# A two-layer graph transformer in one launch: edge tiles paired in the degree count, loads and fills on other queues, one operation for the side sum

## The chip, the cores and the metric

The kernel runs as one program on one core of a Trainium2 chip. The metric is the device time in microseconds (us) of one execution, as the median of several runs. The profile is that of one execution; its times are us from the start of the span unless marked ns. TensorE does the matrix products, VectorE and ScalarE the element-wise work, GpSimd the gathers, and SyncE issues transfers; each engine also has a queue of its own for the transfers that it issues.

## The reference, cut to what matters

There are N = 3125 nodes with D = 256 features and 50,000 edges, sorted by destination. Two layers follow each other. In each, the rows are normalized, a graph convolution and a mixer work on them side by side, their sum is added to the rows, and a mixture of experts (the two best of 8, then of 16) is added after another normalization.

```
xn = layernorm(x)
# layer 0, graph part: 64 edge features beside 256 node features
out_deg = segment_sum(ones, src)                 # how often a node is a source
feat_n  = xn * max(out_deg, 1) ** -0.5
agg     = segment_sum(concat(feat_n[src], edge_attr), dst)
x = x + relu(agg @ W * max(in_deg, 1) ** -0.5 + b) + mixer0(xn)
x = x + experts0(layernorm(x))                   # top 2 of 8, gated
# layer 1, graph part
xn  = layernorm(x)
nb  = segment_sum(edge_weight * xn[src], dst)
out = xn @ W1.T + b1 + (nb + nb * xn) @ W2.T + b2
out = where(out >= 0, out, 0.2 * out);  out = out / norm(out)
x = x + out + mixer1(xn)
x = layernorm_affine(x + experts1(x))            # top 2 of 16
```

The first mixer begins with a logarithmic map of xn, which scales each row by a function of its norm.

## The kernel before, in words

Nodes lie in NT = 25 tiles of 128 rows (NG = 5 groups of GT = 5), and X holds the current rows in on-chip memory from the first load to the end. The kernel is a chain of blocks: within a block each engine has a program of its own, held together by semaphores; at the end of a block all engines meet. `Memory` objects hold buffers and semaphores, and when one is released, its semaphores are cleared behind a barrier.

**Preparation** (`Edges.build`, lines 391 to 628). The edges lie in ET = 392 tiles of 128. To count how often a node is a source, each source index is split into a low digit (64 values) and a high digit (50 values). VectorE makes a one-hot tile of each digit for HB = 14 edge tiles at a time (`one_hot`, L474, two operations), and TensorE sums products of them: 28 rounds, each of 14 products of 64 by 50 columns in bf16 (`add_up`, L611), two buffers in turn, all accumulated in `p_digit`. The wait `summed` on VectorE holds a one-hot pair back until the products that read its buffer two rounds before are done.

```
for h in range(HB):
    mm = pe.matmul(p_digit[0:LOW, 0:HIGH], is_low[k][...][:, :, h],
                   is_high[k][...][:, :, h], start=False, stop=...)
```

Before round 2 VectorE works out and checks the spans of the sorted edges (L482 to L495), whose total TensorE then forms. Beside the rounds VectorE takes the statistics of the node rows (`bn_stats`, L507, four tiles in each of the rounds 4 to 10), waits in round 12 for a square root by ScalarE (L519, the root is L581), and writes the normalized rows XN, two tiles a round (L523). ScalarE's program first waits for the node rows, then issues ten fill transfers (`clear_sums` at L170, six, and `clear_unused` at L176, four, which set sums and unused rows in main memory to a constant), then makes the root, then squares the 25 tiles of XN into `sumsq`. After the last round the counts are copied (L532), two small products turn digits into nodes (L628), ScalarE makes a root, VectorE the reciprocal, and the rows of the graph's table are XN times that factor: 15 tiles by VectorE (L542) and 10 by ScalarE, stored group by group by SyncE. VectorE then works out the row factor of the mixer (a series of small steps, to L570). GpSimd's gathers from the table (L769) begin once it is stored.

**First channel product** (`qkv_channels`). SyncE asks for its weights as the first thing in the block (L876). VectorE scales five tiles of XN by the row factor (L887), TensorE turns (L918) and multiplies them (L928). Then come the mixer and `graph_rows`, where SyncE loads five groups of sums and the rest turns them into new rows.

**Routing** (`Routing.build`, once in each layer). `start_loads` (L154) is a block that only has ScalarE issue transfers (L162). In both layers such a block loads the router's weights and another one the experts' up weights (8 pieces of 1386 KB in the first layer, 4 of 2048 KB in the second). In the routing block VectorE forms mean and root (L2362 to L2373) and the normalized tiles, SyncE stores them (L2350) and then asks for the down weights (L2356), TensorE turns them and forms logits, turns those back (L2507), VectorE takes them (L2385), and works out two choices for each row, their gates and places in lists. GpSimd writes small index tiles and two large ones, `lanes` and `places` (L2341 to L2343).

**Side stage** (`neighbour_rows`, L2039 to L2209): the graph part of the second layer, in six spans of 5, 5, 5, 5, 3 and 2 tiles. For each span TensorE multiplies (L2202, L2205), after ScalarE has copied the turned tiles (L2081); VectorE adds the bias (L2140), forms the slope (L2143), and stages a later group (L2133); ScalarE squares, VectorE forms the inverse norms; then ScalarE multiplies each tile by its inverse norm (`scale`, L2097), GpSimd adds the result to X for the first four spans (L2123) and VectorE for the last two (L2162), and VectorE takes statistics of the new rows (L2164), two spans behind.

The sections changed stand in the functions printed here.

## Time and profile before

| what | us |
|---|---|
| median of 3 runs (2548.01 to 2553.57) | 2551.37 |
| the profiled execution | 2557.09 |
| its span | 2555.4 |
| TensorE busy | 1992.9 (78%) |
| VectorE busy | 1253.3 (49%) |
| GpSimd busy | 1075.6 (42%) |
| ScalarE busy | 623.6 (24%) |

Its stages on the timeline, to the microsecond:

| stage | from | to |
|---|---|---|
| preparation | 0 | 100 |
| first channel product | 100 | 281 |
| mixer | 281 | 737 |
| graph rows | 740 | 797 |
| first routing | 803 | 872 |
| first experts | 872 | 1322 |
| second layer to the sums | 1322 | 2056 |
| side stage | 2056 | 2140 |
| second routing | 2145 | 2218 |
| second experts and end | 2218 | 2555 |

A row of a timeline reads: start, duration, engine, line, operation, result and operands, how many of them stand together, and in brackets the idle time of the engine before it and what ended that. The clock line of the page gives, for 40 equal slices, the granted clock of TensorE in tenths of full speed.

### The profile page before, as it was taken

To read this page: it belongs to the slowest core of one execution; us is meant where nothing else is said; L and a number is where in the kernel's file an instruction comes from. 1 tells how busy PE (TensorE), PEld (TensorE's weight loads), DVE (VectorE), ACT (ScalarE), POOL (GpSimd) and SP (SyncE) were. 2 spreads that over 40 slices of the span, in tenths; PEclk is the share of its full clock that TensorE was granted. 3 is DMA by queue.
4 is the path that set the end of the run, shared out by engine and by line. 5 is a ranking of instruction groups with operands and counts; after the bars stand their busy time and mean duration, and the time that the engine had idled before them with its cause. 6 is when DMAs were issued, how large, how long until landed. Compare 5 with 4: busy or idle time off the path is not lost. (4 is left out here: it accounts for less than half of the span.)

```text
span 2555.4 us, 34439 instructions
## 1 busy us (share of the span) xinstructions
PE 1992.9 (78%) x10490; PEld 1624.8 (64%) x10491; DVE 1253.3 (49%) x3116; ACT 623.6 (24%) x1378; POOL 1075.6 (42%) x1069
## 2 busy tenths in 40 slices
PE   6488786886657499999957777779888864499985
PEld 6355565665545399999953566557766653288874
DVE  7422376666645544444457456414433345433336
ACT  1212233332243021112114111112221124133334
POOL 0356566666611122222211556556666402045542
PEclk9988888988978599999989889889999987599997
DMA  5434444444424311110134223323333234411214
GB/s 189 130 111 118 124 122 120 126 127 126 124 77 194 143 33 34 35 33 32 32 98 150 88 86 97 92 85 98 101 99 97 72 109 176 181 59 61 65 42 157
DMA packets 175984, 258.56 MB, mean 101 GB/s; under 512 B 74097, under 2 KB 139341, under 8 KB 173444
## 3 DMA queue, kind: packets, MB, share of 16 engines
q0 software_dynamic: 49344, 131.89, 17.8%
q1 hardware_dynamic: 106876, 86.73, 10.7%
q10 hardware_dynamic: 19656, 38.68, 4.2%
q8 instruction: 45, 0.74, 0.1%
q14 instruction: 63, 0.52, 0.1%
HBM read 203.27 MB, written 56.86 MB: 102 GB/s over the span
## 5 line engine op out<-in xcount | busy, mean ns | idle before, releaser
L769 POOL DMA_INDIRECT agg_message<-table,edges_src x784 | 773.0, 986 | 628.7 <-issue 227.9
L824 PE MATMUL agg_partial<-agg_message,agg_onehot 128*128 128x321 f32 (+1 forms) x1568 | 438.2, 433 | 40.9 <-DMA agg_message<-table,edges_src 14.2
L824 PEld LDWEIGHTS agg_partial<-agg_message,agg_onehot 128*128 128x128 f32 x1568 | 318.3, 205 | 148.5 <-issue 63.9
L2619 PEld LDWEIGHTS ex_p_h<-ex_xT,ex_own_up 128*128 128x128 f32 (+1 forms) x2464 | 281.2, 192 | 2.7 <-issue 1.4
L2619 PE MATMUL ex_p_h<-ex_xT,ex_own_up 128*128 128x128 f32 (+1 forms) x2464 | 282.0, 276 | 1.0 <-DVE ex_xT L2670 1.0
L2674 DVE COPY ex_own_up<-moe_up 128x1280 f32 x114 | 100.6, 883 | 168.5 <-PE ex_p_h L2619 167.7
L2578 POOL DMA_INDIRECT ex_x<-moe_in,route_token_at x58 | 57.6, 992 | 279.1 <-PE ex_p_x L2609 233.3
L834 ACT COPY agg_span<-agg_partial 128x321 f32<-128x321 f32 (+1 forms) x112 | 44.9, 401 | 414.4 <-PE agg_partial L827 171.8
L2744 POOL DMA_INDIRECT ex_x<-moe_in,route_token_at x66 | 64.7, 980 | 169.8 <-PE ex_p_x L2775 90.2
L2788 PEld LDWEIGHTS ex_p_h<-ex_xT,ex_own_up 128*128 128x128 f32 x1024 | 118.8, 195 | 12.2 <-issue 10.3
L2788 PE MATMUL ex_p_h<-ex_xT,ex_own_up 128*128 128x128 f32 x1024 | 123.5, 280 | 3.2 <-ACT ex_xT L2812 0.9
L800 DVE TENSOR_SCALAR agg_onehot<-edges_node,edges_rel,edges_weight 128x128 f32<-128x128 f32 x392 | 106.1, 359 | 36.6 <-remote 20.5
L2797 PE MATMUL ex_p_y<-moe_down,ex_hT 128*128 x512 | 117.5, 382 | 2.8 <-DVE ex_hT L2839 1.5
L2815 ACT COPY ex_own_up<-moe_up 128x1024 f32 x66 | 67.4, 1044 | 213.5 <-PE ex_p_h L2788 168.1
L2005 PE MATMUL ff_p_h<-ff_xT,layer_w 128*128 128x320 f32 x320 | 100.0, 467 | 24.8 <-ACT ff_hT L1951 12.8
L2662 ACT ACTIVATE ex_gate_h<-ex_p_h 128x640 f32<-128x640 f32 x56 | 39.5, 705 | 315.2 <-PE ex_p_h L2619 315.2
L2839 DVE TENSOR_SCALAR ex_hT<-ex_p_h,ex_up_b 128x128 f32<-128x128 f32 x256 | 70.7, 344 | 91.0 <-PE ex_p_h L2788 89.3
L2021 PE MATMUL ff_p_y<-layer_w,ff_hT 128*128 128x256 f32 x400 | 98.9, 403 | 12.9 <-ACT ff_hT L1951 10.1
L1207 PE MATMUL mix_p_mix<-mix_r_w,mix_prodT 128*128 128x256 f32 x200 | 65.9, 487 | 54.8 <-ACT mix_prodT L1156 42.6
L2797 PEld LDWEIGHTS ex_p_y<-moe_down,ex_hT 128*128 128x128 f32 x512 | 94.6, 190 | 18.1 <-issue 6.5
L2005 PEld LDWEIGHTS ff_p_h<-ff_xT,layer_w 128*128 128x128 f32 x320 | 64.6, 205 | 55.7 <-issue 19.5
L2021 PEld LDWEIGHTS ff_p_y<-layer_w,ff_hT 128*128 128x128 f32 x400 | 79.7, 204 | 25.8 <-ACT ff_hT L1951 10.5
(565 smaller groups left out, 3332.7 us busy)
## 6 DMA issues: line engine op xcount, KB each, us to landing
agg_message<-table,edges_src POOLq DMA_INDIRECT x784
agg_message<-in_edge_rows SPq DMA_DIRECT2D x56, 224.0 KB
moe_up<-in_f_w ACTq DMA_DIRECT2D x8, 1386.0 KB
sums<-agg_span SPq DMA_DIRECT2D x56, 160.5 KB
moe_up<-in_f_w ACTq DMA_DIRECT2D x4, 2048.0 KB
moe_down<-in_f_w SPq DMA_DIRECT2D x4, 2048.0 KB
sums<-agg_span SPq DMA_DIRECT2D x56, 128.0 KB
moe_down<-in_f_w SPq DMA_DIRECT2D x8, 768.0 KB
```

The source lines that it names most:

```text
L769: pool.indirect_dma_start(out=to[:, k * w:k * w + D], out_offset=None, in_=self.table, in_offset=bass.IndirectOffsetOnAxis(ap=self.edges.s ...
L800: ins = dve.tensor_scalar(hot[:, k * P:(k + 1) * P], e.node[:, :], e.rel[:, t:t + 1], e.weight[:, t:t + 1], ALU.is_equal, ALU.mult)
L824: mm = pe.matmul(to, hot[:, k * P:(k + 1) * P], msg[:, k * w:(k + 1) * w], start=(k == 0), stop=(g == 0 and k == GE - 1))
L1207: mm = pe.matmul(p_mix[:, 0:D], prodT[:, q * P:(q + 1) * P], r_w[:, q * D:(q + 1) * D], start=(q == 0), stop=(q == 3))
L2005: mm = pe.matmul(p_h[q % 2][:, s * 512:s * 512 + GH], w1_[:, c * FF + q * P:c * FF + (q + 1) * P], xT[:, c * GN + s * GH:c * GN + (s + 1) ...
L2021: mm = pe.matmul(p_y[n % 2][:, 0:D], hT[:, q * GN + n * P:q * GN + (n + 1) * P], w2_[:, q * D:(q + 1) * D], start=(q == 0), stop=(q == M - 1))
L2619: return pe.matmul(to, own_up[:, o:o + n], xT[:, k * D + c * P:k * D + (c + 1) * P], start=(c == 0), stop=(c == 1))
L2674: dve.tensor_copy(own_up[:, a:b], at(up, e * U0 + a, b - a)).then_inc(up_copied, 1)
L2788: mm = pe.matmul(p_h[k][:, q * P:(q + 1) * P], own_up[k][:, c * H1 + q * P:c * H1 + (q + 1) * P], xT[:, k * D + c * P:k * D + (c + 1) * P] ...
L2797: mm = pe.matmul(p_y[k][:, 0:D], hT[k][:, q * P:(q + 1) * P], at(down, ex[k] * (HQ * D) + q * D, D), start=(q == 0), stop=(q == HQ - 1))
L2815: act.copy(own_up[k][:, :], at(up, expert(act, r, k) * (2 * H1), 2 * H1)).then_inc(up_copied, 1)
L2839: ins = dve.tensor_scalar(hT[k][:, q * P:(q + 1) * P], p_h[k][:, q * P:(q + 1) * P], at(up_b, ex[k] * HQ + q, 1), 0.0, ALU.add, ALU.max)
```

## The change

In the preparation, a product takes two edge tiles: 7 products a round of 128 by 100 columns (two tiles' digits beside each other, read with a step of seven elements), of whose result only the two diagonal blocks count. Four small products instead of two turn digits into nodes. The rows of the table are made straight from X (subtract the mean, multiply by one factor that holds both roots; ScalarE does it with a scale and a bias), so XN is not made there, nor are the squares: `sumsq` follows from the variance. The statistics move to the rounds 8 to 16, three tiles each, the root to 17 to 21. The span checks and the total stand behind the scaling of the table. The fills go from ScalarE's queue to SyncE's, behind the node rows and the weights of the channel product, which are asked for there and no longer in `qkv_channels`.

`graph_rows` asks for the first layer's up weights on SyncE, after the second group of sums has landed; their buffer is held from the start of the kernel, and two earlier buffers lie inside it. The blocks of `start_loads` are gone: the router's weights are loaded by ScalarE in the routing block, and the second layer's up weights by SyncE behind the stores of that block. The two large index tiles are now copies by VectorE of one small one of GpSimd; in the first layer they stand behind the waits for the last turned tile and for the stores. The gates have buffers for the whole kernel. Two more `Memory` objects are released.

In the side stage one VectorE operation for each tile multiplies by the inverse norm and adds to X; ScalarE's multiplications and GpSimd's additions are gone, and a span is finished one span later and no longer two.

Functions that nothing calls any more (`layer_norm`, `combine`, `start_loads`) are taken out. The core of the diff:

```diff
 class Edges, sync
             load_nodes(sp, x, X, tail_cleared, x_loaded)
+            to, of, landed = later
+            sp.dma_start(to, of).then_inc(landed, 16)
+            sp.wait_ge(x_loaded, 32)
+            for sums, cleared in self.fills:
+                clear_sums(sp, const, sums, cleared)
+            rows, cleared = self.unused
+            for r in rows:
+                clear_unused(sp, const, r, cleared)
 class Edges, vector
+            for j in range(2, ET // HB):
+                dve.wait_ge(summed, j - 1)
+                one_hot(j, j % 2)
+                if j == 8:
+                    dve.wait_ge(x_loaded, 32)
+                if 8 <= j < 17:
+                    for i in range(3 * (j - 8), min(3 * (j - 7), NT)):
+                        c.did(dve.bn_stats(stats[:, i * 6:(i + 1) * 6], tile(X, i)))
+                if j == 17:
...
+                if j == 19:
+                    dve.wait_ge(root_ready, 1)
+                    c.step(dve.reciprocal(rstd[:, :], dev[:, :]))
+                    refine(c, rstd, var_eps, dev)
+                if j == 21:
...
+            dve.wait_ge(summed, ET // HB)
+            dve.tensor_copy(by_digit[:, :], p_digit[:, 0:2 * HIGH]).then_inc(split, 1)
...
+            c.step(tt(share[:, :], share[:, :], rstd[:, :], ALU.mult))
+            c.step(stt(out=shift[:, :], in0=mean[:, :], scalar=-1.0, in1=share[:, :], op0=ALU.mult, op1=ALU.mult))
+            dve.sem_inc(norm_ready, 1)
+            for i in range(by_dve * GT):
+                ts(tile(ready_rows, i), tile(X, i), mean[:, i:i + 1], share[:, i:i + 1], ALU.subtract, ALU.mult)\
+                    .then_inc(scaled[0], 1)
             dve.wait_ge(based, 1)
...
 class Edges, scalar
-            act.wait_ge(self.nodes[2], 32)
-            for sums, cleared in self.fills:
-                clear_sums(act, const, sums, cleared)
...
-                act.activation(square[:, :], XN[:, i * D:(i + 1) * D], ACT.Square, accum_out=sumsq[:, i:i + 1]).then_inc(squared, 1)
...
+                act.activation(ready_rows[:, i * D:(i + 1) * D], X[:, i * D:(i + 1) * D], ACT.Identity,
+                               bias=shift[:, i:i + 1], scale=share[:, i:i + 1]).then_inc(scaled[1], 1)
 class Edges, tensor
-                for h in range(HB):
-                    mm = pe.matmul(p_digit[0:LOW, 0:HIGH], is_low[k][:, :].rearrange("p (n t) -> p n t", t=HB)[:, :, h],
...
+                for h in range(HB // 2):
+                    low_2, high_2 = (b[k][:, :].rearrange("p (m h) -> p m h", h=HB // 2)[:, :, h] for b in (is_low, is_high))
+                    mm = pe.matmul(p_digit[:, 0:2 * HIGH], low_2, high_2, start=False, stop=(last and h == HB // 2 - 1))
 qkv_channels
-            sp.dma_start(weight[:, :], w).then_inc(loaded, 16)
...
-                    dve.tensor_scalar(rows[:, t * D:(t + 1) * D], XN[:, i * D:(i + 1) * D],
-                                      scale[:, i:i + 1], None, ALU.mult).then_inc(scaled, 1)
+                    dve.tensor_scalar(rows[:, t * D:(t + 1) * D], X[:, i * D:(i + 1) * D], mean[:, i:i + 1],
+                                      scale[:, i:i + 1], ALU.subtract, ALU.mult).then_inc(scaled, 1)
 graph_rows, sync
+            parts, landed = behind
+            sp.wait_ge(loaded[1], 16)
+            for to, of in parts:
+                sp.dma_start(to, of).then_inc(landed, 16)
 neighbour_rows, vector
-                if s < len(spans) - 2:
-                    dve.wait_ge(added, s + 1)
...
+                for i in range(*spans[s]):
+                    x = X[:, i * D:(i + 1) * D]
+                    c.did(stt(out=x, in0=acc[:, i * D:(i + 1) * D], scalar=inv[:, i:i + 1], in1=x, op0=ALU.mult, op1=ALU.add))
+                c.settle()
 Routing, gpsimd
-            for to, size in ((lanes, P), (places, tj)):
-                pool.iota(to[:, :], pattern=[[1, size], [0, HT]], base=0, channel_multiplier=0,
-                          allow_small_or_imprecise_dtypes=True).then_inc(numbered_c, 1)
 Routing, sync
-            parts, landed = behind
-            if parts:
-                sp.wait_ge(stored, NG * 16)
-            for to, of in parts:
+            sp.wait_ge(stored, NG * 16)
+            for to, of, landed in behind:
                 sp.dma_start(to, of).then_inc(landed, 16)
 Routing, vector
+            dve.wait_ge(made_c, 4)
+            if down_too:
+                dve.wait_ge(turning, NP)
+                dve.wait_ge(stored, NG * 16)
+            for to, n in ((lanes, P), (places, tj)):
+                c.did(dve.tensor_copy(by_tile(to[:, :]), upto[:, 0:n].unsqueeze(2).to_broadcast([P, n, HT])))
             dve.wait_ge(back, NP)
...
 Routing, scalar
+            act.dma_start(weight[:, :], w_in).then_inc(loaded, 16)
+            if bias is not None:
+                act.dma_start(bias_row[:, :], row(bias)).then_inc(loaded, 16)
```

## Rows read from the trace of the kernel before

**Rows 1.** The page, part 2: clock digits of the 40 slices (63.9 us each)

```profile
PEclk9988888988978599999989889889999987599997
```

**Rows 2.** Timeline, 0 to 108 us: start, us, engine, line, operation, count, idle before

```profile
12.42 0.20 DVE L482 COPY edgelist_base<-edgelist_p_base 128x56 f32<-128x56 f32 x1
...
16.06 0.16 DVE L495 TENSOR_TENSOR edgelist_count<-edgelist_count,edgelist_more 128x1 f32<-128x1 f32 x1
...
18.53 16.93 ACTq L170 DMA_DIRECT2D sums<-const_zero  x6
...
22.41 1.40 DVE L507 BATCH_NORM_STATS2 edgelist_stats<-main_X 128x6 f32<-128x256 f32 x4
...
44.12 0.32 DVE L519 RECIPROCAL edgelist_rstd<-edgelist_dev 128x25 f32<-128x25 f32 x1 [6.91 <-ACT edgelist_dev L581]
...
45.35 0.63 DVE L474 TENSOR_TENSOR edgelist_is_low<-edgelist_digit,edgelist_low 128x896 bf16<-128x896 bf16 x1
...
46.32 0.73 DVE L523 TENSOR_SCALAR layer_XN<-main_X,edgelist_mean,edgelist_rstd 128x256 f32<-128x256 f32 x2
...
46.46 24.92 PE L611 MATMUL edgelist_p_digit<-edgelist_is_high,edgelist_is_low 128*64 128x50 bf16 x210 [7.33 <-DVE edgelist_is_high L474]
...
71.49 0.20 DVE L532 COPY edgelist_by_digit<-edgelist_p_digit 64x50 f32<-64x50 f32 x1 [1.58 <-PE edgelist_p_digit L611]
...
72.19 0.60 PE L628 MATMUL edgelist_p_degree<-edgelist_by_digit,edgelist_upper 64*128 64x25 f32 x2
...
74.86 4.03 DVE L542 TENSOR_SCALAR layer_YT<-layer_XN,edgelist_norm_out 128x256 f32<-128x256 f32 x15
...
86.64 0.19 DVE L570 TENSOR_TENSOR mapping_scale<-edgelist_poly,edgelist_inv 128x25 f32<-128x25 f32 x1
...
88.84 1.13 POOL L769 DMA_INDIRECT agg_message<-table,edges_src  x1 [82.61 <-DMA table<-layer_YT]
...
100.47 0.35 DVE L887 TENSOR_SCALAR qkv_rows<-layer_XN,mapping_scale 128x256 f32<-128x256 f32 x1 [13.65 <-PEq L95]
...
104.97 3.12 PE L918 MATMUL qkv_p_turn<-const_ident,qkv_rows 128*128 128x128 f32 x10 [32.18 <-DMA qkv_weight<-in_m_qkv]
```

**Rows 3.** Timeline of TensorE, 104 to 125 us

```profile
108.55 7.41 PE L928 MATMUL qkv_p_out<-qkv_turned,qkv_weight 128*128 128x320 f32 x16 [0.46 <-ACT qkv_turned L944]
...
119.58 4.47 PE L928 MATMUL qkv_p_out<-qkv_turned,qkv_weight 128*128 128x320 f32 x16
```

**Rows 4.** Timeline, 867 to 876 us

```profile
866.64 2.91 PE L2528 MATMUL route0r_p_t<-route0r_XN 128*128 128x112 bf16 x13
```

**Rows 5.** Timeline of the first routing, VectorE and TensorE, 795 to 848 us

```profile
803.54 0.15 DVE L2362 TENSOR_SCALAR route0r_big<-const_valid 128x1 f32<-128x1 f32 x1 [6.53 <-PEq L157]
...
830.50 0.64 PE L2507 MATMUL route0r_p_back<-const_ident,route0r_logitT 8*128 8x8 f32 x3
...
839.01 0.37 DVE L2385 COPY route_logit<-route0r_p_back 128x200 f32<-128x200 f32 x1 [24.56 <-DMA moe_in<-route0r_XN]
...
841.01 2.15 DVE L2394 TENSOR_SCALAR route0r_pick<-route0r_pick 128x25 f32<-128x25 f32 x1
```

**Rows 6.** DMA view, 797 to 880 us: rate in 40 equal parts of the stretch

```profile
GB/s 0 143 422 428 428 419 428 401 444 395 453 399 450 399 427 288 377 383 347 47 60 326 426 426 426 420 420 420 107 0 0 0 4 0 0 0 0 63 63 0
```

**Rows 7.** Timeline of the side stage, 2053 to 2145 us

```profile
2105.79 1.13 PE L2205 MATMUL side_p_o<-layer_gw,side_uT 128*128 128x256 f32 x4 [2.87 <-ACT side_uT L2081]
...
2117.26 1.13 PE L2205 MATMUL side_p_o<-layer_gw,side_uT 128*128 128x256 f32 x4 [1.47 <-ACT side_uT L2081]
...
2127.58 0.67 DVE L2140 TENSOR_TENSOR side_acc<-side_p_o,side_gb 128x512 f32<-128x512 f32 x1
```

**Rows 8.** Timeline of the second routing, 2141 to 2222 us

```profile
2144.95 0.15 DVE L2362 TENSOR_SCALAR route1r_big<-const_valid 128x1 f32<-128x1 f32 x1 [4.67 <-PEq L157]
...
2145.83 3.63 DVE L2370 TENSOR_SCALAR route_mean<-route_mean 128x25 f32<-128x25 f32 x1
...
2149.74 1.82 DVE L2373 TENSOR_SCALAR route1r_var<-route1r_var 128x25 f32<-128x25 f32 x1
```

More of the change, by code:

```diff
@@ L151, in _ @@
                 pool.wait_ge(built, 9)
-def start_loads(nc, pieces, loaded):
-    with nc.Block() as block:
-        @block.scalar
-        def _(act):
-            for to, of in pieces:
-                act.dma_start(to, of).then_inc(loaded, 16)
 def clear_sums(eng, const, sums, cleared):
@@ L467, in _ @@
             c.step(dve.tensor_copy(high[:, :], high_i[:, :]))
-            c.did(dve.memset(upper[:, 0:LOW], 0.0))
-            c.did(dve.tensor_copy(upper[:, LOW:P], const.ident[0:LOW, 0:LOW]))
+            c.step(dve.memset(chosen[:, :], 0.0))
+            for t in range(2):
+                c.did(dve.tensor_copy(chosen[:, t * 3 * LOW + LOW:t * 3 * LOW + 2 * LOW],
+                                      const.ident[:, :].rearrange("p (n t) -> p n t", t=2)[:, :, t]))
             dve.memset(blank[:, :], 0.0).then_inc(hot, 1)
@@ new lines, in _ @@
+            dve.wait_ge(summed, ET // HB)
+            dve.tensor_copy(by_digit[:, :], p_digit[:, 0:2 * HIGH]).then_inc(split, 1)
+            dve.wait_ge(joined, 1)
+            c.step(dve.tensor_copy(degree[:, :], p_degree[:, 0:NT]))
+            c.step(dve.tensor_scalar(degree[:, :], degree[:, :], 1.0, None, ALU.max))
+            dve.sem_inc(root, 1)
+            dve.wait_ge(rooted, 1)
+            c.step(dve.reciprocal(share[:, :], root_of[:, :]))
+            refine(c, share, degree, root_of)
@@ L733, with __init__ @@
 class EdgeSums:
-    def __init__(self, nc, ctx, tag, edges, table, sums, cleared, width, weighted, edge_rows=None):
+    def __init__(self, nc, ctx, tag, edges, table, sums, cleared, width, weighted, edge_rows=None, onehot=None):
         m = Memory(nc, ctx, tag)
@@ L2219, in __init__ @@
         self.tiles = -(-((2 * N + ne * (P - 1)) // P) // 2) * 2
[L2220 removed]
+        self.gate = gate
         self.mean, self.rstd = m.sb("mean", [P, NT]), m.sb("rstd", [P, NT])
@@ L2226, in __init__, with route @@
         self.loaded = m.sem("loaded")
-    def start_weights(self, nc, w, bias):
-        start_loads(nc, [(self.weight[:, :], w)] + ([] if bias is None else [(self.bias_row[:, :], row(bias))]), self.loaded)
-    def route(self, nc, const, X, bias, table, measured=None, behind=((), None)):
+    def route(self, nc, const, X, w, bias, table, measured=None, behind=()):
         with ExitStack() as ctx:
-            self.build(nc, Memory(nc, ctx, f"{self.tag}r"), ctx, const, X, bias, table, measured, behind)
+            self.build(nc, Memory(nc, ctx, f"{self.tag}r"), ctx, const, X, w, bias, table, measured, behind)
     def gates(self, dve, c, asked, exped, biased):
@@ L3076, in build @@
         row_stats = m.sb("row_stats", [P, NT * 6])
+        gates = [m.sb(f"gates{k}", [P, NT]) for k in range(2)]
         graph = ctx.enter_context(ExitStack())
```

422 lines of the change are left out of this document (78 added, 344 removed).

## The prediction, made before the changed kernel ran

> **What bounds the kernel now.** The chain that ended last reaches back only through the final stage, so the stages have to be read one by one: the slices of the page first, for the clock [rows 1], then the timeline of each stage that the diff touches, looking for idle time that every engine shares. Four places show it.
>
> *Preparation (0 to 105).* VectorE builds one-hot tiles, TensorE multiplies them, and the last product releases the count copy at 71.49; the row scaling, the table stores and the first gather at 88.84 hang on that [rows 2]. In the middle, VectorE waits 6.91 us and TensorE 7.33 us for one square root on ScalarE, which stands behind ten fill transfers issued from 18.53 on. At the end, TensorE's first transpose waits for the weights that are only requested when its block begins: it starts at 104.97, though the first row tile begins at 100.47.
>
> *First routing.* Its block begins 6.53 us after the last VectorE work of the stage before, because two weight blocks stand between; then VectorE waits for the stores of the normalized rows until 839.01, although the last logit product is issued at 830.50 and takes 0.64 [rows 5]. The up weights pass through the same transfers: these ran at over 400 GB/s for most of that stretch [rows 6]. One small VectorE operation takes 2.15 us while GpSimd writes its large iotas.
>
> *Side stage.* TensorE waits 2.87 and 1.47 us for ScalarE's copies, which stand behind scaling work, and the last bias addition starts at 2127.58, with 12.7 us still to come until 2140.28 [rows 7]; that end is 2144.95 less 4.67 [rows 8].
>
> *Second routing.* 4.67 us of idle time ahead of the block, then two tiny operations at 3.63 and 1.82 us beside the iotas [rows 8].
>
> **The change, part by part.**
>
> *Rounds of the count.* There are 28 rounds: two one-hot operations and 14 products of 64 by 50 columns before, 7 of 128 by 100 after. A one-hot pair costs VectorE 0.97 us (45.35 to 46.32). 210 products took 24.92 us, 0.118 each, so 1.65 per round [rows 2]. No row shows 128 by 100. The lower bound is that a product costs what it costs now, 0.118; the upper that it doubles, 0.236. The nearest row is the bf16 product of 128 by 112 columns in the first routing: 13 span 2.91 us, 0.21 from start to start [rows 4]. It ran at the lower clock level (slice 14 of the page has a clock digit of 5 [rows 1]). So did the preparation: the slices print a 9 there, but the same 16 matmuls took 7.41 us at 108.55 and 4.47 at 119.58 [rows 3], so the clock rose only in between. For 100 columns I take 0.19, 1.33 per round.
>
> By that: the first two pairs end at 12.42 before [rows 2], so begin at 10.5; with a larger constant to clear, at 10.9. Products start at 12.0. The pair of round 8 waits for the products of round 6: 12.0 + 7 x 1.33 = 21.3. The node rows are there by 18.5 (the fills began on that wait), so no wait for them. Rounds 8 to 16 carry three statistics each at 0.33 (four take 1.40 [rows 2]): eight of 0.97 + 0.99 and one of 1.3, to 38.3. Round 17 with seven small steps 2.2, round 18 1.0, round 19 with reciprocal and refinement 2.2 (44.12 to 45.35), round 20 1.0, round 21 1.4. The square root is no longer behind transfers, so the 6.91 is gone. Round 21's products start at 45.5; seven rounds of 1.33 end at 54.8. Before: 71.49. **16.7 earlier.** At 0.118 VectorE paces all rounds and it is 50.0, at 0.236 it is 59.4.
>
> Given back on the path: two more pairs of degree matmuls, 0.60 each with overlap, 0.8; two more VectorE steps at 0.22, 0.4; the first five table rows from raw rows take 0.33 instead of 0.26 a tile (15 in 4.03 against two in 0.73), 0.4. **Net 15.1.** The normalized copy of the rows (25 tiles) and ScalarE's squares vanish from beside the rounds; that is already in the sum.
>
> The Trainium skill bears on the product's price. Its page TensorE: Matmul & The Clock Gate, in Back-to-back issue gap, lets a cold product stream N columns in N/1.2 ns; that would be an estimated 83 ns here and 93 ns for the row of 112 columns, where the trace has 210. By the page the sum would be 4.8 better.
>
> *Moved behind the table.* The span checks (12.42 to 16.06 before) and the stray total now follow the scaling on VectorE, with the row factor after them. That made VectorE finish at 86.64; now it is some 5.5 us later relative to the scaling. The gather that begins at 88.84 and its drain hold the block until about 100 (next block's first tile 100.47), so 13 us of cover remain 7. If it went, each us would be one us of path.
>
> *Fills.* All ten transfers leave ScalarE's queue for SyncE's, behind three edge loads, two row loads and the qkv weights, ahead of the five table stores. Issued from 18.5, they held ScalarE until 42.5; the table stores come at about 60. Nothing waits behind them until then: 0.
>
> *qkv weights.* Loaded before the fills. TensorE can start with the first row tile, 100.47 + 0.35 + 0.2: **3.9**.
>
> *Up weights, first layer.* Eight transfers, 8 x 2772 columns x 128 x 4 bytes = 11.4 MB, move from ScalarE's own block to SyncE in the graph stage, behind all five loads of the sums. At 400 GB/s [rows 6] they take 28 us of a stage that has 50 left. The two blocks go: 6.53 idle becomes about 1.0, **5.5**. The stores find free transfers, so the logits are taken 0.1 after 831.1: **7.8**. GpSimd's two large iotas become two VectorE copies between the normalizing and the last logits, where VectorE waited 24.56 us: 0, and the 2.15 falls to 0.2: **2.0**. Router weights are now requested at the block's start; the first transpose needs two normalized tiles some 3.6 us later, enough for a small load. Without that cover, up to 1 us each.
>
> *Side sum.* ScalarE's 25 scalings and GpSimd's four additions become 25 VectorE operations of 0.33 to 0.40. The copies for TensorE no longer stand behind scalings and VectorE is not slowed by GpSimd: TensorE gains 2.5 + 1.5. The fourth bias addition then starts at about 2108.5, 2.4 before its 2110.85, and from there VectorE is the pace. An addition takes 0.67 for two tiles [rows 7], so 1.5 for five, 0.95 for three, and the slope step after it the same; a sum and its statistics 0.33 + 0.35 a tile; a scale chain 1.4 (reciprocal and refinement alone 1.2 [rows 2]). In order: addition and slope of five tiles 3.0, chain 1.3, sums of five 3.4, addition and slope of three 1.9, chain 1.5, sums of five 3.4. So the last addition starts at 2123 instead of 2127.6; after it come addition and slope of two 1.3, chain 1.4, sums of three 2.1, chain 1.4, sums of two 1.4, that is 7.6 instead of 12.7. 4.6 + 5.1 less 0.5 for waits in between: **9.2**; 5 if VectorE's new work sits on the path twice, 11 with no wait at all.
>
> *Second routing.* One block's wait falls from 4.67 to 1.1: **3.6**. No large iotas: 3.63 + 1.82 becomes 0.3: **5.3**. The up weights go behind the stores, with the down weights 16.8 MB, 40 us at 420 GB/s [rows 6]; behind stores that end some 15 us into a stage of over 60 they are in before the experts start.
>
> *Two more semaphore releases* with a barrier each: no row shows one alone. Between 0 and the 4.67 that a whole block with its loads cost [rows 8]; nearer the lower end, since nothing is loaded: 0.45 each, **-0.9**.
>
> Sum: 15.1 + 3.9 + 15.3 + 9.2 + 8.9 - 0.9 = 51.5. The profiled execution took 2557.09 (span 2555.4), 5.7 over the median of the runs shown, 2551.37. From the median: 2500.
>
> **The rivals.**
>
> *VectorE paces every round* (products at up to 0.13): 4.8 better, **2495**. For it: 114 columns in 0.118 now. Against it: 0.21 for 112 streamed columns, also read with gaps between elements. The page named above would have it so. 0.2.
>
> *No gain per product pair* (0.236): 4.6 worse, **2504**. For it: load and stream would both double. Against: 128-column loads in the 0.21. 0.15.
>
> *Part of the routing or side gain is given back*: router weights late in both routings (2), VectorE operations at the upper price and a scale chain on the path (5), a drain that ends the preparation instead of the gather (6): **2513**. 0.07.
>
> *The clock stays low in the first experts*: they follow the first routing, whose idle TensorE brings the lower level; now they begin about 40 us earlier. At the lower level the same matmuls took 1.66 times as long at least [rows 3]. To eat 51.5 us, 78 us of TensorE work must move to that level, more than one whole slice from 9 to 5; beyond that the kernel is **slower**, 2560 at 90 us. Against it: in slices 15 to 20 the clock is 9 after the same kind of idle stretch. 0.03.
>
> **How the numbers follow.** The forecast has 0.55: 2500, by itself 2495 to 2506. The range adds the two price cases and the 3 us by which runs differ: 2489 to 2512. Outside are the last two cases and the edges of the others. A measurement here can tell 0.2%, 5 us: faster 0.96, same 0.01, slower 0.03.
>
> **What would show it.** Count copy at 55 (50 or 59 by the rivals); no square-root wait; first gather near 73; first transpose within 1.2 us of its block; logits taken at once after the last logit product in the first routing; no two-input GpSimd work in the side stage, which ends in 75 instead of 84 us; no small VectorE operation over 1 us in the second routing. Wrong would be a wait of the table stores for fills, experts waiting for up weights, or a routing still waiting for its stores.

## The result, and the profile after

The changed kernel takes **2494.67 us** in the median of 10 runs (2480.39 to 2514.16), the kernel before 2549.55 in the median of 10 (2542.12 to 2554.28): a ratio of 0.9793, 95% interval 0.9762 to 0.9824, so 45 to 61 us less. Forecast were 2500 us, 51.5 less than before. The profiled execution took 2504.13 (span 2502.4). A ratio, here and below, is of fast runs alone (two of the six of the repetition below, 2513.76 and 2516.12, count as slow), so it need not be that of the medians beside it.

The preparation first, against [rows 2]: timeline of the changed kernel (start, duration, engine, line, operation, count, idle before and its releaser).

```profile
12.80 0.62 DVE L287 TENSOR_TENSOR edgelist_is_low<-edgelist_digit,edgelist_low 128x896 bf16<-128x896 bf16 x1 [0.44 <-PE edgelist_p_digit L418]
...
13.92 0.63 DVE L287 TENSOR_TENSOR edgelist_is_low<-edgelist_digit,edgelist_low 128x896 bf16<-128x896 bf16 x1
...
15.26 0.63 DVE L287 TENSOR_TENSOR edgelist_is_low<-edgelist_digit,edgelist_low 128x896 bf16<-128x896 bf16 x1 [0.27 <-PE edgelist_p_digit L418]
...
18.99 17.13 SPq L159 DMA_DIRECT2D sums<-const_zero  x6
...
39.30 0.23 ACT L392 ACTIVATE edgelist_dev<-edgelist_var_eps 128x25 f32<-128x25 f32 x1 [34.84 <-DVEq L314]
...
41.30 0.31 DVE L317 RECIPROCAL edgelist_rstd<-edgelist_dev 128x25 f32<-128x25 f32 x1
...
53.58 0.26 DVE L323 COPY edgelist_by_digit<-edgelist_p_digit 128x100 f32<-128x100 f32 x1 [1.41 <-PE edgelist_p_digit L418]
...
58.38 4.94 DVE L335 TENSOR_SCALAR moe_up<-main_X,mapping_mean,edgelist_share 128x256 f32<-128x256 f32 x15 [0.15 <-DVE edgelist_shift L332]
...
60.11 5.76 SPq L250 DMA_DIRECT2D table<-moe_up  x5
...
72.08 1.13 POOL L575 DMA_INDIRECT agg_message<-table,edges_src  x1 [65.86 <-DMA table<-moe_up]
...
77.07 0.19 DVE L386 TENSOR_TENSOR mapping_scale<-mapping_scale,edgelist_rstd 128x25 f32<-128x25 f32 x1
...
83.68 0.41 DVE L690 TENSOR_SCALAR qkv_rows<-main_X,mapping_mean,mapping_scale 128x256 f32<-128x256 f32 x1 [6.43 <-PEq L95]
...
84.24 3.09 PE L721 MATMUL qkv_p_turn<-const_ident,qkv_rows 128*128 128x128 f32 x10 [16.55 <-DVE qkv_rows L690]
```

The count copy is at 53.58 (forecast 55) instead of 71.49. The root at 39.30 is taken at 41.30 with no wait; the fills are SyncE's, and the first table store leaves at 60.11 as soon as five rows are scaled (58.38 on). The first gather is at 72.08 (forecast 73), the row factor is ready at 77.07 before the block ends, and the first transpose starts 0.56 after the first row tile. At that transpose the kernel is 20.73 ahead of [rows 2] (104.97), where 15.1 + 3.9 = 19.0 were forecast.

The routings and the side stage, against [rows 5, 7, 8]: timelines of the changed kernel.

```profile
776.77 0.15 DVE L2133 TENSOR_SCALAR route0r_big<-const_valid 128x1 f32<-128x1 f32 x1 [1.18 <-PEq L95]
...
781.58 6.82 SPq L2123 DMA_DIRECT2D moe_in<-route0r_XN  x5
...
805.00 0.64 PE L2287 MATMUL route0r_p_back<-const_ident,route0r_logitT 8*128 8x8 f32 x3
...
805.68 0.37 DVE L2163 COPY route_logit<-route0r_p_back 128x200 f32<-128x200 f32 x1 [0.96 <-PE route0r_p_back L2287]
```

```profile
2062.16 1.48 DVE L1922 SCALAR_TENSOR_TENSOR side_xn<-side_xn,side_acc 128x1280 f32<-128x1280 f32 x1
...
2065.08 2.07 DVE L1946 SCALAR_TENSOR_TENSOR main_X<-side_acc,side_inv,main_X 128x256 f32<-128x256 f32 x5
...
2084.99 0.67 DVE L1929 TENSOR_TENSOR side_acc<-side_p_o,side_gb 128x512 f32<-128x512 f32 x1
...
2093.98 0.15 DVE L2133 TENSOR_SCALAR route1r_big<-const_valid 128x1 f32<-128x1 f32 x1 [0.73 <-PEq L95]
...
2094.72 0.18 DVE L2141 TENSOR_SCALAR route_mean<-route_mean 128x25 f32<-128x25 f32 x1
```

In the first routing the block follows at once, the stores go out in 6.8 us where transfers are free, and the logits are taken 0.04 after the last product (805.00 + 0.64). In the side stage 8.3 us remain after the last bias addition, in the second routing none of the small operations takes more than 0.32.

Which differences belong to the change? Twelve further profiles, of the changed kernel again and of kernels that differ from it in one or two places, give the spread of each stage where those places are elsewhere. A stage lasts from its first row to that of the next.

| stage, us | before | changed | spread of the 11 to 13 profiles of the changed kind |
|---|---|---|---|
| count copy to first gather | 17.35 | 18.50 | 18.47 to 18.50 |
| first row tile to first transpose | 4.50 | 0.56 | 0.56 |
| first transpose to the mixer's first row | 175.81 | 181.02 | 174.41 to 182.06 |
| mixer, to the first row of graph rows | 459.29 | 454.64 | 449.67 to 470.34 |
| graph rows, with the idle time behind it | 63.47 | 56.87 | 56.12 to 57.66 |
| first routing: to the logits | 35.47 | 28.91 | 27.64 to 29.12 |
| first routing: from there | 33.28 | 31.32 | 31.27 to 31.63 |
| second layer's attention | 181.77 | 183.02 | 176.78 to 188.76 |
| its feed-forward | 413.19 | 407.92 | 405.63 to 420.35 |
| side stage | 83.51 | 77.43 | 75.53 to 77.60 |
| idle before the second routing | 4.67 | 0.73 | 0.73 to 0.91 |
| second routing: to the logits | 33.80 | 29.18 | 28.21 to 29.18 |

In the mixer, the attention, the feed-forward and the first channel product the row of before lies inside the spread of the changed kind: their differences say nothing of the change. The others lie outside. Taken at the middle of the spread they give 20.7 at the first transpose, 6.6 + 7.1 + 1.8 in the first routing, 6.9, 3.9 and 5.1 from the side stage to the second logits: 52.1.

The table leaves some stages out. The first experts (450.53 before; 449.18 to 450.79) and the first stage of the second layer (138.99; 137.87 to 144.68) lie inside the spread. From the second logits to VectorE's first row of the experts it is 0.5 shorter (54.77; 53.98 to 54.66). The second experts from that row on (257.92; 258.51 to 261.07) and the final stage (63.94; 64.31 to 65.53), whose code is unchanged, are 1.9 and 1.0 longer; TensorE's mean granted clock in them was 0.996 and 0.767 before, 0.990 to 0.995 and 0.760 to 0.765 in the others. With these three the stages outside the spread give 49.7.

One loss shows at a fixed point. Behind the first experts, where two more `Memory` objects are released than before, VectorE stands idle ahead of the second layer's first row for 5.29 to 5.34 in the thirteen profiles and for 4.56 before. The row of the kernel before, then of the changed one:

```profile
1322.83 0.55 DVE L1524 MEMSET kv_v<- 128x258 f32 x2 [4.56 <-PEq L95]
```

```profile
1286.83 0.55 DVE L1331 MEMSET kv_v<- 128x258 f32 x2 [5.30 <-PEq L95]
```

### The profile page after: what moved, and what is told of

Same layout as the page of the kernel before. It is cut to its first block and busy times, and to the rows that moved or that the text cites. A ratio compares the mean times of both kernels' runs of the same rounds, so it can differ in the third digit from the quotient of the medians.

```text
span 2502.4 us, 33936 instructions
## 1 busy us (share of the span) xinstructions
PE 1983.4 (79%) x10298; PEld 1603.6 (64%) x10299; DVE 1247.2 (50%) x3124; ACT 600.2 (24%) x1303; POOL 1047.1 (42%) x1063
## 5 line engine op out<-in xcount | busy, mean ns | idle before, releaser
L630 PE MATMUL agg_partial<-agg_message,moe_up 128*128 128x321 f32 x784 | 236.3, 452 | 29.4 <-DMA agg_message<-table,edges_src 11.9
L630 PEld LDWEIGHTS agg_partial<-agg_message,moe_up 128*128 128x128 f32 x784 | 154.9, 199 | 102.0 <-issue 43.6
L630 PE MATMUL agg_partial<-agg_message,agg_onehot 128*128 128x256 f32 x784 | 196.6, 406 | 15.9 <-DMA agg_message<-table,edges_src 11.0
L630 PEld LDWEIGHTS agg_partial<-agg_message,agg_onehot 128*128 128x128 f32 x784 | 159.9, 206 | 47.2 <-issue 20.9
L2577 PEld LDWEIGHTS ex_p_y<-moe_down,ex_hT 128*128 128x128 f32 x512 | 94.6, 190 | 17.9 <-issue 6.3
```

Of the source, the lines that this page charges most:

```text
L630: mm = pe.matmul(to, hot[:, k * P:(k + 1) * P], msg[:, k * w:(k + 1) * w], start=(k == 0), stop=(g == 0 and k == GE - 1))
L2577: mm = pe.matmul(p_y[k][:, 0:D], hT[k][:, q * P:(q + 1) * P], at(down, ex[k] * (HQ * D) + q * D, D), start=(q == 0), stop=(q == HQ - 1))
```

## The experiments

Each starts from the changed kernel and alters one thing, two in two of them. Times of the kernel are set against the kernel before, on the same chip.

**The changed kernel once more.**

> The changed kernel once more, unaltered. Theory: the terms of the sum are fixed, so the count copy (53.6), the first gather (72.1), the first transpose (84.2) and the idle time ahead of both routings (below 1.2) repeat within 0.3 us, while the stages with long TensorE work (first channel product, mixer, feed-forward of the second layer) differ by several us from profile to profile, because the granted clock goes up and down in them at other places. Rival: those stages repeat too (within 1 us), so the 5 us lost between the first transpose and the end of the first channel product (20.7 ahead, then 15.5) and the 5 us won in each of the two later stages belong to the change.

It took 2500.38 (2475.04 to 2516.12, 6 runs), ratio 0.9763 (0.9709 to 0.9816). The fixed points repeat: count copy 53.62, first gather 72.12, first transpose 84.33. From there to the mixer it took 174.41 where the first profile has 181.02, in the mixer 465.10 against 454.64. The clock lines of the two pages, first that of the changed kernel and then that of its repetition, show where:

```profile
PEclk9988889888988799999979888889999888599997
```

```profile
PEclk9998889888979699999979889889999988599997
```

The same program has its 8 and 9 digits, the granted clock, at other places, in slices 3, 12 to 14, 25 and 32. In the first profile the lead over before falls in the first channel product (the same product starts at 122.27 and 101.45, 20.8 apart, and a later one at 150.14 and 134.76, 15.4 apart); since the repetition passes that stage 6.6 us faster, this is no loss of the change. One profile therefore can't settle a term of 4 us that lies behind such a stage; its fixed points can.

**One edge tile in a product.**

> The changed kernel with one edge tile in a product again: 14 products of 64 by 50 columns a round, two degree products. Theory: a round that TensorE paces goes from 1.33 to 1.65, some 14 of 28 (the others carry statistics or small steps and VectorE paces them at 1.95 or more), so 4.5 us more at the count copy, 0.9 less for two degree products: first gather at 75.7 instead of 72.1. The rest of the 17 us then comes from the square root and from the normalized copy that is gone. Rival: the pairing carries the gain, all 28 rounds longer by 0.32: count copy at 62.6, first gather 80.

```diff
-    for h in range(HB // 2):
-        pe.matmul(p_digit[:, 0:2 * HIGH], low_2, high_2, ...)
+    for h in range(HB):
+        pe.matmul(p_digit[0:LOW, 0:HIGH], is_low..., is_high..., ...)
```

Timeline of this kernel:

```profile
53.11 0.63 DVE L285 TENSOR_TENSOR edgelist_is_low<-edgelist_digit,edgelist_low 128x896 bf16<-128x896 bf16 x1 [0.58 <-PE edgelist_p_digit L415]
...
54.76 0.62 DVE L285 TENSOR_TENSOR edgelist_is_low<-edgelist_digit,edgelist_low 128x896 bf16<-128x896 bf16 x1 [0.59 <-PE edgelist_p_digit L415]
...
59.70 0.20 DVE L321 COPY edgelist_by_digit<-edgelist_p_digit 64x50 f32<-64x50 f32 x1 [2.23 <-PE edgelist_p_digit L415]
```

The pace is 1.65 a round; the count copy comes 6.1 later (59.70), the first gather 5.2 (77.26), the kernel takes 2514.13 (ratio 0.9866, 0.9825 to 0.9906; the repetition on the same chip 0.9763). Less than the rival's 9, more than the 4.5 expected: the rounds that TensorE paces in the changed kernel take not 1.33 but 1.23 in the mean (its pairs begin at 12.80, 13.92 and 15.26, so 1.12 and 1.34 in turn), and 14 times the difference to 1.65 is 5.9. So of the 17.9 us at the count copy the pairing is worth 6.1, and 11.8 are left. The wait for the root was 6.91 of them, and the span checks ahead of the third round (12.42 to 16.06 [rows 2]) 3.6; the rest, 1.3, is not traced further. The normalized copy alone was worth little: beside it the products of before took 24.92 for 15 rounds [rows 2], 1.66 a round, and here without it 1.65. With it VectorE's round would be an estimated 1.70 (0.97 and 0.73 [rows 2]), above the 1.23 of the paired products, so the pairing could hardly have paid in those rounds; no run tests that.

**Operands side by side, and only the moving one.**

> The changed kernel with the product's two operands read as columns that lie side by side instead of every seventh, so its sums are not the counts. Theory: the price of a product is load plus stream, whatever the step: 0.186 from start to start as now, count copy at 53.6 within 0.3. Rival: the step of seven elements makes the reads slow; then a product falls to 0.12 or less, VectorE paces all rounds, and the count copy comes at 50 to 51.

> The changed kernel with only the moving operand (100 columns) read side by side, the stationary one (128 columns) still every seventh; its sums are not the counts. Theory: the step costs on the moving operand, as its columns pass one after the other: 0.082 to 0.09 from start to start, count copy at 49.4. Rival: the load of the stationary operand is what the step slows (0.162 for 128 columns), and the price stays at 0.16, count copy 53.6.

```diff
-    low_2, high_2 = (b[k][:, :].rearrange("p (m h) -> p m h", h=HB // 2)[:, :, h] for b in ...)
+    low_2, high_2 = is_low[k][:, h * P:(h + 1) * P], is_high[k][:, h * 2 * HIGH:(h + 1) * 2 * HIGH]
```

Neither kernel forms the counts, and of each there is a single run. Timeline of the changed kernel, one round:

```profile
23.25 1.30 PE L418 MATMUL edgelist_p_digit<-edgelist_is_high,edgelist_is_low 128*128 128x100 bf16 x7 [0.64 <-DVE edgelist_is_high L287]
```

Timeline of the kernel with both operands side by side:

```profile
14.20 0.77 PE L418 MATMUL edgelist_p_digit<-edgelist_is_high,edgelist_is_low 128*128 128x100 bf16 x7 [0.20 <-DVE edgelist_is_high L287]
...
14.60 0.51 DVE L287 TENSOR_TENSOR edgelist_is_high<-edgelist_digit,edgelist_high 128x700 bf16<-128x700 bf16 x1
...
15.57 0.52 DVE L287 TENSOR_TENSOR edgelist_is_high<-edgelist_digit,edgelist_high 128x700 bf16<-128x700 bf16 x1
...
49.39 0.26 DVE L323 COPY edgelist_by_digit<-edgelist_p_digit 128x100 f32<-128x100 f32 x1 [0.86 <-PE edgelist_p_digit L418]
```

Timeline of the kernel with only the moving operand so:

```profile
19.60 0.79 PE L418 MATMUL edgelist_p_digit<-edgelist_is_high,edgelist_is_low 128*128 128x100 bf16 x7 [0.19 <-DVE edgelist_is_high L287]
...
50.00 0.26 DVE L323 COPY edgelist_by_digit<-edgelist_p_digit 128x100 f32<-128x100 f32 x1 [0.89 <-PE edgelist_p_digit L418]
```

My theory of load plus stream fell. A product takes 0.082 from start to start with both operands side by side, 0.084 with only the moving one so, and 0.162 with every seventh column of both (medians within the rounds). VectorE paces all rounds, a pair each 0.97 (14.60 to 15.57), and the count copy is at 49.39 and 50.00. So the price lies in the step between the columns of the moving operand.

**A layout that has both.**

> The changed kernel with the one-hot tiles laid out so that each product's 128 and 100 columns lie side by side (seven blocks, inside each the digit, then the two tiles), so that the counts are right again. Theory: a product then costs what it cost in the run with dense reads (0.082 from start to start), VectorE paces every round at 0.97 a pair, or 1.95 with three statistics, and the count copy comes at 49.4 to 50, the first gather at 68. Rival: runs of two elements slow VectorE's one-hot operations to one element a cycle and more (0.9 and 0.7 in place of 0.53 and 0.43): 18 us more of VectorE work, count copy past 60, slower than the changed kernel.

> The same, and ScalarE, idle in the preparation until 39, sums the rows and their squares for 12 of the 25 node tiles; VectorE takes statistics of 13 only. Theory: VectorE paces the rounds, so 12 x 0.36 less 0.6 for the extra small steps comes off: count copy 3.7 before that of the kernel with the dense layout alone, about 45.7. Rival: ScalarE's 24 operations with a sum cost over 0.8 each and the wait for them at round 18 takes the gain: count copy 48 or later.

```diff
+    shape = [P, HB // 2, w, 2]
+    dve.tensor_tensor(to.rearrange("p (h n t) -> p h n t", h=HB // 2, t=2),
+                      digit[:, 0:2 * w].rearrange("p (n t) -> p n t", t=2).unsqueeze(1).to_broadcast(shape),
+                      at(of, i * HB, HB).rearrange("p (h t) -> p h t", t=2).unsqueeze(2).to_broadcast(shape), ALU.is_equal)
```

The second kernel adds, on ScalarE, a copy and a square with a running sum for each of 12 node tiles. Timeline of the first kernel, then of the second:

```profile
11.83 0.52 DVE L288 TENSOR_TENSOR edgelist_is_high<-edgelist_digit,edgelist_high 128x700 bf16<-128x700 bf16 x1
...
12.26 0.62 DVE L288 TENSOR_TENSOR edgelist_is_low<-edgelist_digit,edgelist_low 128x896 bf16<-128x896 bf16 x1
...
49.34 0.26 DVE L325 COPY edgelist_by_digit<-edgelist_p_digit 128x100 f32<-128x100 f32 x1 [0.86 <-PE edgelist_p_digit L420]
```

```profile
19.38 1.08 DVE L309 BATCH_NORM_STATS2 edgelist_stats<-main_X 128x6 f32<-128x256 f32 x3 [1.36 <-DMA main_X<-in_x]
...
46.11 0.26 DVE L333 COPY edgelist_by_digit<-edgelist_p_digit 128x100 f32<-128x100 f32 x1 [0.86 <-PE edgelist_p_digit L434]
```

One-hot operations keep their price (0.52 and 0.62) in blocks of two, and this layout forms the counts: copy at 49.34, first gather 67.82, 4.3 before the changed kernel. ScalarE's sums end at 29.1, well ahead of round 18, and give 3.2 more at the count copy and the first gather (64.59). That is less than the 3.7 expected; the rounds are now early enough for VectorE to wait for the node rows (1.36 at 19.38). The kernels took 2493.33 (ratio 0.9751, 0.9715 to 0.9787) and 2493.17 (0.9766, 0.9728 to 0.9805): both faster than before, but against the changed kernel's 0.9793 and 0.9763 neither time can show 4 or 7 us. Their gain is shown at the first gather alone.

**The weights of the channel product.**

> The changed kernel with the weights of the first channel product asked for in that block again. Theory of the prediction: the first transpose starts 3.9 later, at about 88.1, and the stage ends 3.9 later after the first gather (181.8 instead of 177.9), as does the kernel. Rival: the stage is paced by the edge gathers and the granted clock behind that first wait, so the transpose comes 3.9 later and the stage still ends 176 to 179 after the first gather.

```diff
 class Edges, sync
-            to, of, landed = later
-            sp.dma_start(to, of).then_inc(landed, 16)
 qkv_channels, sync
+            sp.dma_start(weight, w_in).then_inc(loaded, 16)
             edge_sums.feed(sp, groups)
```

Timeline of TensorE in this kernel:

```profile
88.21 2.12 PE L720 MATMUL qkv_p_turn<-const_ident,qkv_rows 128*128 128x128 f32 x7 [20.63 <-DMA layer_XN<-in_m_qkv]
```

The first transpose is 4.03 later after the first row tile (4.59 against 0.56), and from it to the mixer 181.96, inside the spread: the stage doesn't take the delay back. From the first gather it ends after 198.20, where twelve other profiles have 186.62 to 194.24. This speaks against the rival and does not rule it out, as it is one profile of a stage with a spread of 7.6 us; the times (2507.89, ratio 0.9843, 0.9796 to 0.9891, beside 0.9763) point the same way without settling it.

**The fills on ScalarE.**

> The changed kernel with the ten fill transfers issued by ScalarE again, ahead of its first square root. Theory: they hold ScalarE from 18.9 to about 43, the root waits behind them, and VectorE waits for it in round 19: about 2.2 us, so the count copy is at 55.8 instead of 53.6 and the first gather at 74.3. The old place of the root (round 12) would have made it much more. Rival: with the root asked for in round 17 and needed in round 19 there is slack enough, and nothing moves (count copy within 0.5 of 53.6).

```diff
 class Edges, scalar
+            act.wait_ge(self.nodes[2], 32)
+            for sums, cleared in self.fills:
+                clear_sums(act, const, sums, cleared)
...
             act.wait_ge(var_ready, 1)
```

Timeline of this kernel:

```profile
35.83 6.85 ACTq L165 DMA_DIRECT2D moe_out<-const_zero  x4
...
42.72 1.28 ACT L392 ACT_TABLE_LOAD   x1 [42.57 <-issue]
...
44.27 0.32 DVE L311 RECIPROCAL edgelist_rstd<-edgelist_dev 128x25 f32<-128x25 f32 x1 [2.90 <-ACT edgelist_dev L392]
...
56.55 0.26 DVE L317 COPY edgelist_by_digit<-edgelist_p_digit 128x100 f32<-128x100 f32 x1 [1.41 <-PE edgelist_p_digit L418]
```

The root waits behind the last fill and a table load of 1.28 that now follows it too; VectorE waits 2.90 and the count copy comes 2.97 later. So the queue matters even with the later root: 3 us, of the 6.91 before. The kernel took 2529.39 on a chip where before took 2574.78 (0.9809, 0.9769 to 0.985).

**The side stage of before.**

> The changed kernel with the side stage of before: ScalarE scales, GpSimd adds, two spans behind. Theory: the stage takes 84 us again instead of 78.1, the staging beside GpSimd's first addition takes some 4 us instead of 1.5, and after the last bias addition 12.7 us remain instead of 8.3; the kernel is 6 us slower. Rival of the prediction's size: 9.2 slower, which would mean that the 1.9 us by which the loads landed later in the changed kernel's profile hid a part.

```diff
-                    c.did(stt(out=x, in0=acc[...], scalar=inv[:, i:i + 1], in1=x, op0=ALU.mult, op1=ALU.add))
+                    act.activation(y, y, ACT.Copy, scale=inv[:, i:i + 1]).then_inc(scaled, 1)
...
+                pool.tensor_tensor(x, x, acc[:, a * D:b * D], ALU.add).then_inc(added, 1)
```

Timeline of this kernel in the side stage:

```profile
2076.68 3.10 POOL L1930 TENSOR_TENSOR main_X<-main_X,side_acc 128x1280 f32<-128x1280 f32 x1 [77.32 <-ACT side_acc L1904]
...
2076.95 4.19 DVE L1940 SCALAR_TENSOR_TENSOR side_xn<-side_xn,side_acc 128x1280 f32<-128x1280 f32 x1
...
2106.01 3.19 DVE L1950 SCALAR_TENSOR_TENSOR side_acc<-side_acc 128x512 f32<-128x512 f32 x1
```

The stage takes 86.01, against 75.53 to 77.60 with the new sum: 8.4 to 10.5 us, around the 9.2 of the sum. Staging takes 4.19 beside GpSimd's addition (1.48 in the changed kernel), the slope of two tiles 3.19, and 12.71 remain after the last bias addition (8.27). The 6.1 of the two main profiles is below that: in the changed one the first staging began 1.9 later after the stage's start (8.75 against 6.85), which hid a part, and the stage of before took 83.51 where this run takes 86.01, a difference of one profile each that no run explains. The kernel took 2530.58 (0.9832, 0.9799 to 0.9866).

**The up weights, alone and with the router's.**

> The changed kernel with the first layer's up weights loaded by ScalarE in a block of their own ahead of the routing. Theory: the block's end costs 4.9 (8 issues and a barrier) and the stores of the normalized rows wait behind 11.4 MB, so the logits are taken some 35 us after the block's first VectorE work instead of 28.9, 6.5 more; together 11.5 slower. Rival: the stores are not held back by these loads but by something of the routing itself, and only the 4.9 return.

> The changed kernel with both blocks of weight loads ahead of the first routing as before: the router's weights first, then the up weights. Theory: the 23.6 us that the block with the up weights alone cost inside the routing were the router's weights, asked for behind 11.4 MB; with them loaded first the logits are taken 35.5 after the block's first VectorE work (28.9 now), and 6 us of idle time stand ahead of the block (1.0 now). 11.5 to 12 slower than the changed kernel. Rival: the stores alone wait that long, and the logits come 50 us after the start again.

```diff
-            graph_rows(..., row_stats, (up_parts, up_loaded))
+            graph_rows(..., row_stats, ((), up_loaded))
+            start_loads(nc, [(routing.weight[:, :], a["f0_router"])], routing.loaded)
+            start_loads(nc, up_parts, up_loaded)
```

The first of the two kernels lacks the line of the router's weights, which stay in the routing block. Timeline of that one, then of the second:

```profile
781.46 4.21 ACTq L162 DMA_DIRECT2D moe_up<-in_f_w  x8
...
786.10 0.34 ACTq L2263 DMA_DIRECT2D route_weight<-in_f_router  x1
...
814.07 1.97 PE L2282 MATMUL route0r_p_t<-const_ident,route0r_XN 128*128 128x128 f32 x8 [35.93 <-DMA route_weight<-in_f_router]
```

```profile
786.17 0.15 DVE L2144 TENSOR_SCALAR route0r_big<-const_valid 128x1 f32<-128x1 f32 x1 [6.75 <-PEq L157]
...
821.51 1.47 DVE L2168 COPY route0r_XN<-route0r_upto 128x1664 bf16<-128x1664 bf16 x2 [24.44 <-DMA moe_in<-route0r_XN]
...
822.90 0.36 DVE L2174 COPY route_logit<-route0r_p_back 128x200 f32<-128x200 f32 x1
```

Alone, the block costs 4.7 of idle time (5.82 ahead of the routing instead of 1.15 to 1.18) and 23.6 more to the logits: an 8 KB load asked for at 786.10 behind 11.4 MB holds the first transpose until 814.07. The kernel takes 2548.15 (0.9896, 0.9867 to 0.9925). With the router's weights loaded first, TensorE is done in 27 us, and the logits come 36.74 after the block's first operation because VectorE waits 24.44 for the stores: 8.4 above the middle of the spread, plus 5.6 of idle time (6.75 instead of 1.15 to 1.18). The kernel takes 2510.87 (0.9817, 0.9776 to 0.9859). The two moves hold together: asking for the router's weights in the block is free only because the up weights have left it.

**The iotas.**

> The changed kernel with the two large index tiles written by GpSimd in both routings. Theory: in the second routing VectorE's two small operations take 3.5 and 1.8 us again beside them (0.2 each now), so the normalized rows begin 5.2 us later after the block's first operation (8.1 instead of 3.0); in the first routing one operation takes about 2 us. Together 7 us slower. Rival: without the weights' transfers of before beside them the iotas slow VectorE less, under 2 us in the second routing.

```diff
+            for to, size in ((lanes, P), (places, tj)):
+                pool.iota(to[:, :], pattern=[[1, size], [0, HT]], ...).then_inc(numbered_c, 1)
-            for to, n in ((lanes, P), (places, tj)):
-                c.did(dve.tensor_copy(by_tile(to[:, :]), upto[:, 0:n].unsqueeze(2).to_broadcast([P, n, HT])))
```

Timeline of this kernel at the start of the second routing, VectorE and GpSimd:

```profile
2113.35 4.17 POOL L2121 IOTA route1r_lanes<- 128x1664 bf16 x1
...
2113.57 4.00 DVE L2147 TENSOR_SCALAR route_mean<-route_mean 128x25 f32<-128x25 f32 x1
...
2117.49 2.13 POOL L2121 IOTA route1r_places<- 128x832 bf16 x1
...
2117.62 0.19 DVE L2149 SCALAR_TENSOR_TENSOR route1r_var<-route1r_var,route1r_tmp 128x25 f32<-128x25 f32 x1
...
2117.84 1.82 DVE L2150 TENSOR_SCALAR route1r_var<-route1r_var 128x25 f32<-128x25 f32 x1
```

The normalized rows begin 8.13 after the block's first operation (2.95 in the changed kernel), 5.2 as expected. No weights pass beside them here, so the rival falls. To the logits 32.98, 4.3 above the middle of the spread: some 0.9 of the 5.2 is taken back. In the first routing 2.0 return. The kernel took 2527.98 (0.9818, 0.9782 to 0.9854).

## Why the prediction came out, and which of its steps did not

- **Rounds of the count**: forecast 16.7 earlier at the count copy, measured 17.9. The pieces were mis-sized and partly cancelled. A product was taken at 0.19 from the row of 112 columns and takes 0.162; a round at 1.33 and takes 1.23. The rival of VectorE pacing every round (0.13 or less) did not hold for the kernel as changed, and no gain per pair (0.236) did not either. The kernels of the experiments with the moving operand side by side do what the first of these rivals said: VectorE paces every round.
- **The reason given for the price failed**: the row of 112 columns [rows 4] was believed for its column count, and the gaps between its elements (a step of thirteen) were only mentioned. The runs show that the gaps are about half the price: 0.082 side by side, 0.162 with a step of seven. The rule of the Trainium skill, page TensorE: Matmul & The Clock Gate, section Back-to-back issue gap, gives N/1.2 ns for a cold product (one at the lower clock level), an estimated 83 ns here; the runs with the moving operand side by side agree with it, and that with the step takes about twice as long. Weighing it against a row that also had the step was no test of it.
- **Given back on the path**: forecast 1.6. From count copy to first gather it is 18.50 instead of 17.35, so 1.15.
- **Moved behind the table, and fills at nothing**: the row factor is ready at 77.07, 6.6 before the next block; the stores wait for no fill. As forecast.
- **Weights of the channel product**: forecast 3.9, measured 3.94 at the first transpose; the run with late weights supports that it reaches the end of the stage.
- **First routing**: forecast 5.5 + 7.8 + 2.0. Measured 6.6 with the graph stage in it, 6.4 to 7.8 and 1.7 to 2.0. The bound "up to 1 us each" for the router's weights without their cover was wrong by far: with the transfers full it is 23.6.
- **Side sum**: forecast 9.2 (5 to 11). In the two profiles 6.1, in the run that puts it back 8.4 to 10.5. After the last bias addition 4.4 instead of 5.1, in part since a sum costs 0.41 a tile (65.08 on: five in 2.07) and not 0.33.
- **Second routing**: forecast 3.6 + 5.3; 3.94, and 5.2 of which 4.3 to 5.6 reach the logits.
- **Two more releases**: forecast 0.9 lost. At the fixed point behind the first experts 0.7 to 0.8 are lost (5.29 to 5.34 idle, 4.56 before). Of the two releases that come there one (`moe0b`) is new and one (`route0`) stood behind the side stage before; the second new one (`mapping`) stands behind the mixer. That the releases are the price is inferred from their place; no run takes them out.
- **Low clock in the first experts**: they took 449.84, before 450.53, so that rival did not come.

Together 51.5 were forecast; the stages outside the spread give 49.7, the medians 54.9, with an interval of 45 to 61: the time can't tell these apart. That the sum came so close is in part luck: the preparation with the weights gave 20.7 where 19.0 were forecast, the side stage 6.9 for 9.2, and no term has the 2.9 lost in the second experts and the final stage. There TensorE's mean granted clock was a little lower than before; why is left open.

## What to carry to other kernels

Read a stage's gain at fixed points (the first row behind a wait), and judge what lies behind a stage with a moving clock only by several profiles of the same kernel. When a nearby row is to price an operation, it has to agree in how the operands lie as well as in how many columns there are. A small load can be asked for late only where no large one stands ahead of it; two moves that look separate may be one.

## What the runs showed of the hardware

- The step between the moving operand's columns set the price of a bf16 product: 100 columns in 0.082 us side by side, in 0.162 with every seventh element, with 128 stationary columns loaded either way (0.084 when only the moving operand lay side by side). Before, 50 columns with a step of fourteen took 0.118.
- Some operations of VectorE ended only when GpSimd's instruction beside them did: the small one at 2113.57 ends at 2117.57, its iota at 2117.52; the one at 2117.84 at 2119.66, its iota at 2119.62. The staging of 1.48 beside the addition of 3.10 took 4.19. Not every one is held: the operation at 2117.62 took 0.19, though GpSimd's row of 2117.49 had begun. The Trainium skill, page GPSIMD Engine Reference, section Specifications, has the two engines share their interfaces to on-chip memory, with conflicts for VectorE operations of two inputs or in a two-port performance mode; the staging has two inputs and agrees, the operation at 2117.62 has two and was not held.
- A transfer of 8 KB asked for behind 11.4 MB from the same queue landed some 28 us later (asked for at 786.10; 814.07 is the start of the first product that waits for it).
